# Decoder layer: half of Wq split on ScalarE and GpSimd and transposed by DMA, the front's order changed, two last expert pairs combined as rows, one group of zero products left out

**Trace summary.** The page is one execution under the profiler, slowest core; times in us unless marked ns, Lnnn a source line. Parts: engine busy times, 40 slices in busy tenths (PEclk is TensorE's granted clock), DMA queues, the critical chain, the costliest instruction groups (busy, mean ns, idle before and its releaser), DMA issues.

```text
span 441.5 us, 7508 instructions
## 1 busy us (share of the span) xinstructions
PE 411.5 (93%) x2776; PEld 242.0 (55%) x2776; DVE 331.9 (75%) x640; ACT 274.3 (62%) x358; POOL 65.8 (15%) x92
## 2 busy tenths in 40 slices
PE   7999999798999899999999899999998999999991
PEld 4688644244445454455555446555785666666651
DVE  4598769999969778979978988979768654554334
ACT  4546649879868658879769788867725222233333
POOL 3251710004104104104113101000301000000000
PEclk9999999999999999999999999999999999999998
DMA  8965636999999999999999999989998999999441
GB/s 249 381 167 111 151 79 128 184 186 196 210 183 208 164 191 198 219 201 213 196 198 194 160 196 206 190 141 204 161 273 213 263 235 258 255 256 253 64 50 42
DMA packets 239468, 84.20 MB, mean 191 GB/s; under 512 B 199176, under 2 KB 238920, under 8 KB 239176
## 3 DMA queue, kind: packets, MB, share of 16 engines
q1 hardware_dynamic: 239194, 83.49, 94.6%
q10 hardware_dynamic: 238, 0.23, 0.1%
HBM read 33.83 MB, written 0.46 MB: 78 GB/s over the span
## 4 chain that ended last, share of the span: by engine, by line
PE 54%; DVE 18%; SPq 12%; DMA 8%; ACT 3%; issue 3%; POOL 0%; DVEq 0%; ACTq 0%
PE ps L884 8%; DMA ra<-ra 7%; SPq L446 6%; DVE ra L1582 6%; SPq L438 6%; PE ps L1141 6%; PE ps L1100 5%; DVE ra L1555 5%; PE ps L1069 4%; PE ps L946 3%; PE ps L848 3%; PE ps L1127 3%; PE ps L850 3%; PE ps L849 3%; PE ps L896 2%
## 5 line engine op out<-in xcount | busy, mean ns | idle before, releaser
L1582 DVE SCALAR_TENSOR_TENSOR ra<-ra,rr 128x1500 f16<-128x1500 f32 x56 | 99.6, 1778 | 15.2 <-DMA ra<-ra 14.4
L884 PE MATMUL ps<-ra,c 128*128 128x448 f16 x504 | 103.2, 352 | 3.0 <-DMA ra<-ra 2.7
L1287 ACT ACTIVATE ra<-ra,rr 128x1500 f16<-128x1500 f32 x56 | 86.1, 1538 | 25.2 <-issue 25.2
L1555 DVE CUSTOM_DVE_ANT_0 ra<-ps,rb 128x1500 f32<-128x1500 f32 x56 | 96.3, 1720 | 6.9 <-PE ps L850 5.1
L1278 ACT ACTIVATE ra<-ra,nm 128x1500 f32<-128x1500 f32 x56 | 86.5, 1545 | 18.1 <-DVE nm L1555 18.1
L884 PEld LDWEIGHTS ps<-ra,c 128*128 128x128 f16 x504 | 48.2, 98 | 48.1 <-issue 3.1
L848 PE MATMUL ps<-rb,rc 128*128 128x500 f16 x168 | 62.9, 375 | 5.7 <-ACT rb L1258 2.9
L850 PE MATMUL ps<-rb,rc 128*128 128x500 f16 x168 | 62.7, 374 | 0.0
L849 PE MATMUL ps<-rb,rc 128*128 128x500 f16 x168 | 62.7, 373 | 0.0
L557 POOL CAST c<-rb 128x512 f16<-128x512 f32 x24 | 14.6, 610 | 144.1 <-DVE ra L1582 119.7
L848 PEld LDWEIGHTS ps<-rb,rc 128*128 128x128 f16 x168 | 16.3, 97 | 24.5 <-ACT rb L1258 4.2
(11 more groups left out here) (214 smaller groups left out, 551.6 us busy)
## 6 DMA issues: line engine op xcount, KB each, us to landing
ra<-in_L_ffn_w_gate SPq DMA_DIRECT2D x6, 768.0 KB, 5.5
ra<-in_L_ffn_w_up SPq DMA_DIRECT2D x6, 768.0 KB, 7.7
ra<-in_L_ffn_w_down SPq DMA_DIRECT2D x6, 768.0 KB, 10.3
rb<-in_ctx SPq DMA_DIRECT2D x16, 256.0 KB
ra<-in_L_xattn_Wq SPq DMA_DIRECT2D x1, 2048.0 KB, 10.9
ra<-in_L_xattn_Wo SPq DMA_DIRECT2D x1, 2048.0 KB, 18.6
ra<-ra SPq DMA_TRANSPOSE x123, 4.3
rb<-in_ctx SPq DMA_DIRECT2D x8, 192.0 KB
```

What stands on the lines that cost most here:

```text
L884: last = nc.tensor.matmul(o, c16[:, (g // 2) % 4, ch, t, :], PT[:, ph, t, cols], start=(t == 0 and ch == 0 and ph == 0), stop=(t == KT - 1 ...
L1287: nc.scalar.activation(PH[:, m % 2, 0:SK], sc[:, m % 3, :], ACT.Copy, scale=rr[:, m % 3:m % 3 + 1]).then_inc(p_high, 1)
L1555: nc.vector.tensor_tensor_reduce(out=sc[:, n % 3, :].rearrange("p (k s) -> p k s", s=KB), in0=ps[:, NB * (n % 2):NB * (n % 2 + 1), 0:KB], ...
L1582: nc.vector.scalar_tensor_tensor(PL[:, m % 2, 0:SK], sc[:, m % 3, :], rr[:, m % 3:m % 3 + 1], PH[:, m % 2, 0:SK], ALU.mult, ALU.subtract). ...
```

**Starting point.**

| what | before |
|---|---|
| median of 3 runs | 442.49 us (441.86 to 442.83) |
| profiled execution: time, span | 443.25 us, 441.5 us |
| TensorE matmuls busy | 411.5 us (93%) |
| VectorE busy | 331.9 us (75%) |
| ScalarE busy | 274.3 us (62%) |
| GpSimd busy | 65.8 us (15%) |
| DMA queue q1, share of 16 engines | 94.6% |
| granted TensorE clock, mean | 0.996 |

**Reference program.**

```python
# x (8, 56, 256), ctx (8, 1500, 128); linear attention has 8 heads of 32,
# cross attention 16 query heads on 8 key/value heads of 128
x = layernorm(x + linear_attention(x, w_qkv, w_proj, b_proj))
q = (x @ Wq)                       # (8, 16, 56, 128)
k, v = ctx @ Wk, ctx @ Wv          # (8, 8, 1500, 128), each used by two query heads
a = softmax(q @ k.T / sqrt(128)) @ v
x = layernorm(x + a @ Wo)
# 64 experts of width 96, 6 of them chosen per token by grouped top-k, 48 places each
y = sum over chosen experts of w_e * (silu(x @ w_gate_e) * (x @ w_up_e)) @ w_down_e
shared = (silu(x @ ws_gate) * (x @ ws_up)) @ ws_down
out = layernorm(x + y + shared)
```

**Patch.** The plan of the front:

```diff
-         ("WqT", 8, "b"), ("G", 8, "v"), ("M", 4, "b"), ("lin", 4, "v"), ("M", 4, "b"),
-         ("aoT", 2, "a"), ("WvT", 2, "a"), ("proj", 4, "v"), ("W2", 4, "b"), ("x1T", 2, "b"),
+         ("WqT", 4, "b"), ("G", 8, "v"), ("M", 4, "b"), ("lin", 4, "v"), ("WvT", 2, "a"), ("W2", 2, "b"),
+         ("aoT", 2, "a"), ("W2", 1, "b"), ("proj", 4, "v"), ("W2", 1, "b"), ("M", 4, "b"), ("x1T", 2, "b"),
          ("W2", 4, "b"), ("Qt", 6, "b")]
```

All three compute engines follow this order; the jump of three banks ahead of the last ten fills goes. Heads 8 to 15 of Wq take another way:

```diff
+        wq16 = c16[:, 1:3]...            # 2 halves x 2 x 1024, in the place of contexts 1 and 2
+        wq_rest = wq_in[:, :, DMA_HEADS * D:]
 # SyncE, after the loads of context 0 and its mask
+            for hl in range(2):
+                for c in range(CC):
+                    sp.wait_ge((wq_high, wq_low)[hl], c + 1)
+                    sp.dma_start_transpose(wqT[:, hl, DMA_HEADS:, c, :], wq16[:, hl, c, :]).then_inc(wqT_dma, 16)
 # the loads of the router and of the shared expert move behind the first context transposes
 # GpSimd, ahead of split_context(0)
+            for c in range(CC):
+                pool.wait_ge(wq_scaled, c + 1)
+                nc.gpsimd.tensor_tensor(wq16[:, 1, c], wq_rest[:, c], wq16[:, 0, c], ALU.subtract).then_inc(wq_low, 1)
 ...
+            pool.wait_ge(wqT_dma, 16 * 2 * CC)
             pool.wait_ge(ln_out, NT)
 # TensorE
-            for i in range(8):
+            for i in range(DMA_HEADS // 2):
                 o = fill("WqT", i)
 ...
+            multiply_W2(3)
+            pe.wait_ge(wqT_dma, 16 * 2 * CC)
+            for i in range(4, 8):
+                multiply_M(i)
 # ScalarE, high_wq behind kv 1 and 2, scale_wq ahead of the first M
+            def high_wq(c):
+                act.wait_ge(wq_dma, 16)
+                nc.scalar.mul(wq16[:, 0, c], wq_rest[:, c], IN_UP).then_inc(wq_high, 1)
+            def scale_wq(c):
+                act.wait_ge(wq_high, c + 1)
+                nc.scalar.mul(wq_rest[:, c], wq_rest[:, c], IN_UP).then_inc(wq_scaled, 1)
```

The last batch and the end:

```diff
             weigh_part(0)
-            pe.wait_ge(masked, TILES)
-            stay_warm(2, 4)
             weigh_part(1)
 ...
-                final = n == PAIRS - 2
+                final = n == PAIRS - 3
 ...
             combine(PAIRS - 4)
+            combine(PAIRS - 3)
             down(STEPS - 1)
-            combine(PAIRS - 3)
-            combine(PAIRS - 2)
 ...
-            pe.wait_ge(o_high, GP * NG)
-            pe.wait_ge(o_low, GP * NG)
-            for j in range(NT):
-                for hl in range(2):
-                    last = nc.tensor.matmul(..., dispT[..., j, GP - 1, :], o_hl[:, (PAIRS - 1) % 4, hl, :], ...)
+            for n in (PAIRS - 2, PAIRS - 1):
+                pe.wait_ge(o_high, n + 1)
+                pe.wait_ge(o_low, n + 1)
+                for j in range(NT):
+                    for hl in range(2):
+                        last = nc.tensor.matmul(..., dispT[..., j, n % GP, :], o_hl[:, n % 4, hl, :], ...)
 # ScalarE and VectorE: the copies of y^T now stand ahead of the high and low rows of the last two pairs
```

More of the change, by code:

```diff
@@ L77, with __init__ @@
 JOINT = JOBS - 2
-EARLY_W2, LATE_W2 = range(4), range(4, 8)
+LATE_W2 = range(4, 8)
+DMA_HEADS = 8
 FIRST_HEADS = 6
 LATE_HEADS = QH - FIRST_HEADS
-LAST_FILLS = 10
 class Fills:
-    def __init__(self, plan, ahead, skipped):
+    def __init__(self, plan):
         self.where, self.by = {}, []
@@ L94, in __init__ @@
             self.by += [engines[i % len(engines)] for i in range(n)]
-        self.bank = [(f + skipped * (f >= len(self.by) - ahead)) % 8 for f in range(len(self.by))]
+        self.bank = [f % 8 for f in range(len(self.by))]
     def earlier(self, f):
@@ L269, in decoder_kernel @@
         M_last = oT[:].rearrange("p s h t -> p (s h t)").rearrange("p (s h b c) -> p s h b c", s=2, h=8, b=CC)
+        wq16 = c16[:, 1:3].rearrange("p s l k d -> p (s l k d)")[:, 0:2 * CC * (QH - DMA_HEADS) * D]
+        wq16 = wq16.rearrange("p (l c n) -> p l c n", l=2, c=CC)
+        wq_rest = wq_in[:, :, DMA_HEADS * D:]
         def M(half, h, n=1):
@@ L345, in decoder_kernel @@
         low_trans, low_copied = sem("low_trans"), sem("low_copied")
+        wq_scaled, wq_high, wq_low, wqT_dma = sem("wq_scaled"), sem("wq_high"), sem("wq_low"), sem("wqT_dma")
         cT_trans, cT_copied = sem("cT_trans"), sem("cT_copied")
@@ L378, in decoder_kernel @@
         y_added, shift_set, out_act = sem("y_added"), sem("shift_set"), sem("out_act")
-        front = Fills(FRONT, LAST_FILLS, NB)
+        front = Fills(FRONT)
         def front_wait(eng, name, i=0):
@@ L467, in _ @@
             load_mask(1)
+            sp.dma_start(gw[:], gate_w.rearrange("(k p) e -> p k e", p=P)).then_inc(small_dma, 16)
+            sp.dma_start(gbias[:], bias.rearrange("(a e) -> a e", a=1).to_broadcast([P, E])).then_inc(small_dma, 16)
+            sp.dma_start(wsgu[:, :, 0, :], ws_gate.rearrange("(k p) f -> p k f", p=P)).then_inc(small_dma, 16)
+            sp.dma_start(wsgu[:, :, 1, :], ws_up.rearrange("(k p) f -> p k f", p=P)).then_inc(small_dma, 16)
+            sp.dma_start(wsd[:], ws_down).then_inc(small_dma, 16)
             for part in range(3):
@@ L720, in _ @@
             front_wait(pe, "WkT", 1)
-            front_wait(pe, "WqT", 6)
-            front_wait(pe, "WqT", 7)
+            front_wait(pe, "WqT", 2)
+            front_wait(pe, "WqT", 3)
             def multiply_M(i):
@@ L748, in _, with multiply_W2 @@
                 last.then_inc(filled, 1)
-            for i in range(4, 8):
-                multiply_M(i)
+            pe.wait_ge(wv_dma, 16)
+            for i in range(2):
+                o = fill("WvT", i)
+                for g in range(4):
+                    last = nc.tensor.transpose(o[:, D * g:D * (g + 1)], wv_in[:, 4 * i + g, :], ident[:])
+                last.then_inc(filled, 1)
+            def multiply_W2(i):
+                o = fill("W2", i)
+                if i in (0, 2):
+                    front_wait(pe, "WvT", i // 2)
+                for n in range(2):
+                    h = 2 * i + n
+                    last = nc.tensor.matmul(o[:, C * n:C * (n + 1)], wvT[:, h // 2, :], wo_in[:, h, :],
+                                            start=True, stop=True)
+                last.then_inc(filled, 1)
+            pe.wait_ge(wo_dma, 16)
+            for i in range(2):
+                multiply_W2(i)
             pe.wait_ge(ao_ready, 1)
@@ L757, in _ @@
                 last.then_inc(filled, 1)
[L759 to L764, removed]
+            multiply_W2(2)
             front_wait(pe, "wpT")
@@ L827, in late_queries @@
                 if k < 2:
-                    front_wait(pe, "W2", LATE_W2[-1])
+                    front_wait(pe, "Qt", FIRST_HEADS - 1)
                 else:
@@ L1192, in _ @@
                                      start=(j % 2 == 0 and c == 0), stop=False, skip_group_check=True)
-            pe.wait_ge(o_high, GP * NG)
-            pe.wait_ge(o_low, GP * NG)
             pe.wait_ge(dT_dma[(NG - 1) % 2], 16 * ((NG - 1) // 2 + 1))
-            for j in range(NT):
-                for hl in range(2):
[L1198 to L1201, removed]
+            for n in (PAIRS - 2, PAIRS - 1):
[3 more added lines that the diff above has]
+                    for hl in range(2):
+                        last = nc.tensor.matmul(ps[:, j // 2, C * (j % 2):C * (j % 2 + 1)], dispT[:, (NG - 1) % 2, j, n % GP, :],
+                                                o_hl[:, n % 4, hl, :], start=False, stop=(n == PAIRS - 1 and hl == 1),
+                                                skip_group_check=True)
+                    if n == PAIRS - 1 and j % 2:
+                        last.then_inc(yb_filled, 1)
         @block.scalar
@@ L1233, in _ @@
                               take("kv", j)[:, C:2 * C].rearrange("p (h d) -> p h d", d=HD), 1.0 / IN_UP).then_inc(emptied_a, 1)
+                if j in (1, 2):
+                    high_wq(j - 1)
             for i in mine("WqT"):
@@ L1236, in _, with high_M, high_W2 @@
                               take("WqT", i), IN_UP).then_inc(emptied_a, 1)
-            for i in range(8):
+            def high_M(i):
                 nc.scalar.mul(M(0, 2 * i, 2).rearrange("p a b c -> p (a b c)"), take("M", i),
                               M_SCALE).then_inc(emptied_a, 1)
-            for c in mine("aoT"):
-                nc.scalar.copy(aoT[:, c, :], take("aoT", c)).then_inc(emptied_a, 1)
+            def high_W2(i):
+                nc.scalar.mul(W2[:, 0, 2 * i:2 * i + 2, :].rearrange("p a b -> p (a b)"),
+                              take("W2", i), W_UP).then_inc(emptied_a, 1)
+            for c in range(CC):
+                scale_wq(c)
+            for i in range(4):
+                high_M(i)
             for i in mine("WvT"):
@@ L1244, in _ @@
                                take("WvT", i)).then_inc(emptied_a, 1)
-            def high_W2(i):
-                nc.scalar.mul(W2[:, 0, 2 * i:2 * i + 2, :].rearrange("p a b -> p (a b)"),
```

(28 more changed lines are left out.)

**After the run.** Run time went down by 0.83%.

The changed kernel took 438.61 us (437.22 to 439.76, 6 runs) against 442.35 us (441.3 to 443.15, 6 runs) for the kernel before. The ratio is 0.9917, with a 95% interval of 0.9897 to 0.9937: 3.7 us faster (2.8 to 4.6).

A forecast was written before the change was run, and what follows sets the result against it. All three changed places were taken as bounded by TensorE: front 2.4, middle 0.7 and end 0.5 us sum to 3.6 us, from 442.49 to 438.9 us, range 436.9 to 441.3.

The forecast's parts named there:

- The front: Up to the query products: half the Wq transposes leave TensorE, so queries start at about 45.2 us, 2.4 us earlier.
- The end: Final combination and y: with two pairs as rows, copies of y run beneath the last down product; 0.5 us gained.
- these waits: Front: with four VectorE evictions, not eight, G and the first four M groups no longer wait; first M 2.6 us earlier.
- the wait for the attention output: Front: the reordering fills TensorE's wait for ao with WvT and two W2 groups; no separate size given.
- The landing: Front: the four new DMA transposes land at an estimated 33 us, not needed before about 37.5 us.
- The middle passes the shift on: Tiles up to the last batch: TensorE's queue stays the same, so the earlier start should pass through.
- The zero products: Last batch, 1.03 us between two weighted sums: leaving them out counts 0.7 us, as part three also waits for transposes.
- eight more row products: End: the price of the second pair as rows, 1.04 us, in place of one combination of 0.86 us.
- the transposes land only at 44 us: Front, strongest way to slower: Wq transposes queue behind Wo and context on the DMA rings; 4 us late, 445 us.
- the middle swallow the earlier start: Tiles, milder way to slower: the middle, its DMA engines nearly full, swallows the earlier start; 441.3 us is left.

**Why the prediction was right, and where its sizes were off.**

**The main cause.** The front carries most of the gain. With half of the Wq transposes taken off TensorE and its other work moved ahead of their use, the first query products start 2.43 us earlier (45.14 against 47.57 us), out of 3.92 us between the two traces. With the front alone changed the kernel took 0.9935 of the time before (0.9911 to 0.9959), and its last store came 2.28 us earlier in the trace. The prediction had 2.4 us and the queries at 45.2 us. The end, with two expert pairs as rows, gives 0.85 us more.

**How the front gains: mostly as forecast.** From the first Wq transpose to the first product of M = Wq Wk^T takes 4.73 us (18.64 to 23.37) where it took 7.12 us (18.77 to 25.89). Of these 2.39 us, 1.75 are TensorE's own: sixteen transposes take 1.91 us where 32 took 3.66. The other 0.64 us are shorter waits for VectorE, whose four evictions take 2.48 us where eight took 4.88. The prediction had these waits gone altogether; one of 0.47 us is left, where there had been two. From the first M to the queries nothing is gained (21.77 against 21.68 us), since TensorE has the same work and hardly a gap. The prediction let the new order fill the wait for the attention output; that wait was only 0.30 us, and a new one of 0.33 us, for ScalarE's copy of Wv^T, stands in its place.

**Why the DMA path needs the new order.** The prediction said that the last four M groups, moved under the layernorm, would not need the DMA transposes before about 37.5 us. With the transposes by DMA but the old order, TensorE waited 5.09 us for them, ran the next 48 products partly at the lower clock (4.48 instead of 2.85 us), and the kernel took 445.09 us, 1.0059 of before. With the new order but all transposes on TensorE, the way from the first Wq transpose to the queries took 29.49 us against 28.80, and the time was level (0.9984, 0.9952 to 1.0016) although that kernel had the new end too. Its 0.69 us more are one wait of 0.70 us, which comes from a bank jump that only that kernel combined with the new order; so the order by itself is shown to give nothing, and not shown to cost anything. Together, transposes by DMA and new order take 26.50 us. The landing was estimated at 33 us and came by 34.1 us at the latest, still 3.6 us ahead of its use at 37.74 us.

On why ScalarE and GpSimd have to make two halves first: the Trainium skill, "DMA: Bandwidth & Descriptors", section "DMA Transpose (X-bar)", says that the DMA transpose takes 2-byte types only. The rows agree in so far as its sources are the f16 halves (128x1024 f16 from 128x1024 f32); a 4-byte one was not tried here.

**The middle passes the shift on: right.** The DMA engines are busy 90% or more in nearly every slice of it, yet every kernel with an earlier start of the queries ended earlier. But the step had no figure for scatter. From the queries to the first part of the last batch, eight traces took 258.1 to 260.1 us, and the two of the changed kernel (258.47 and 258.10 us) were on the short side, against 259.86 us before. With the same front and the same tiles, two other kernels took 259.64 and 260.05 us. The 1.39 us that this stretch shows in the comparison of the two traces is thus not shown to belong to the change.

**The zero products: the size was off, or rather not one size.** The prediction counted 0.7 us for leaving them out, with a doubt about the last tile's transposes. Where TensorE waited for nothing else, the stretch from the first to the third part of the last batch shortened from 14.86 to 14.1 us, 0.75 us. In the changed kernel it took 15.62 us in one trace, with 0.64 us of waiting for VectorE's normalised x and 0.60 us for the last DMA transpose, and 14.44 us in another, with 0.22 us for VectorE and none for DMA. With the zero products put back the kernel took 438.27 us, no slower than 438.61 us. So the saving is real TensorE time which is handed back whenever VectorE or the last transpose is late. The traces lean towards a gain: from the queries to the third part, the three kernels with the zero products took 274.7 to 275.3 us and the five traces without them 272.3 to 274.1 us. The times do not show it, and what it is worth on average is open, within about 1 us.

**The end: mis-sized.** The prediction had 0.5 us and the traces show 0.85 us from the last step to the final sum (9.97 to 9.12 us, and the same 9.12 or 9.13 us in all six traces with the new end). Its row of 1.69 us, read as the final combination, holds the last two expert pairs; the sum itself used the right 0.86 us for one. What it had wrong was the price of eight more row products, 1.04 us, the length of a group of eight by itself. Sixteen rows take 1.91 us where eight took 1.04, so they add 0.87 us, as much as the four combination products in whose place they stand. What is gained is TensorE's idle time before the transposes of y, gone whole: 0.78 us, where the prediction had the copy's own 0.69 us. These terms give 0.77 of the 0.85 us.

**The forecast ways to slower.** One had the transposes land only at 44 us, behind the loads; they landed by 34.1 us. The wait that it feared appeared only in the old order, because TensorE came for them at 28.27 us. The other had the middle swallow the earlier start; with the front alone changed the store came 2.28 us earlier, so it did not.

So the forecast 438.9 us beside the measured 438.61 us rests on a front sized rightly, an end sized 0.35 us too small, and a saving of 0.7 us in the last batch that did not come through in every execution. That the sum came so close is in part luck: in the trace of the changed kernel the stretch from the first to the third part is 0.76 us longer than before, and the 1.39 us from the tiles, which are not shown to be the change's, hide it.

**What to carry to other kernels.**

Work moved from the bounding engine to a slower path pays only if the bounding engine has other work to do until the result lands. So change the order and the path together, and test each alone; when testing, look whether the single change brings a wait of its own, as the kept bank jump did here. Where the path is too slow, the price is the wait and, behind it, a lower clock. A saving just ahead of a point where TensorE waits for DMA should be sized from several traces: here two of the same kernel differed by 1.18 us (15.62 and 14.44 us).

**What the runs showed of the hardware.**

After a wait of 5.09 us of TensorE the granted clock was 0.62 from 33 to 35 us and 0.53 from 35 to 37 us, near the lower level of 1.2 GHz, and it was 1.00 again (2.4 GHz) from 37 us; with 1.6 us lost in 48 products this added a third to the wait. In another run, the one with the new order and no DMA transposes, the clock was 0.72 from 7 to 10 us and 0.71 from 10 to 13 us, after an idle time of 1.52 us, and the front ran 1.04 us late from there on. Two other kernels with the same instructions there idled 1.56 and 1.64 us and kept 1.00, so what made the clock fall in that run is not shown. The Trainium skill, "TensorE: Matmul & The Clock Gate", section "Part 1: The HAM clock gate", tells of two states, one at half the rate of the other. The traces agree in so far as the granted clock of a stretch lay between 0.53 and 1.00 here, and the same 48 products took 4.48 us partly at the lower level against 2.85 us.

A DMA transpose of 128x1024 in 16 bits took 4.1 to 5.5 us from issue to landing in the front of the changed kernel, beside the loads, and 5.2 to 5.8 us in the kernel with the old order; four of them held SyncE's queue for 7.98 us.
